# A graph network on one core: straight code on four engines, 17 parked chunks instead of 25, and the dense chunks' root and normalisation one iteration later

### What does this kernel compute?

```python
# x: 50000 x 128; src, dst: 25000 edges, dst ascending; edge_attr: 25000 x 128
def sage(h, Wl, bl, Wr):
    mean = segment_sum(h[src], dst) / maximum(count(dst), 1)
    return mean @ Wl.T + bl + h @ Wr.T
h = relu(sage(x, Wl0, bl0, Wr0)); h = relu(sage(h, Wl1, bl1, Wr1)); h = sage(h, Wl2, bl2, Wr2)
x = layernorm(x + h)
q = (x @ Wq)[src]; k = (x @ Wk)[dst]; v = (x @ Wv)[dst]          # 8 heads of 16
attn = (q * (k + edge_attr @ Wek) * 0.25).sum_per_head() @ W_exp
attn = segment_softmax(attn, src)
agg = segment_sum(attn * (v + edge_attr @ Wev), src)
return layernorm(x + (x @ Wv - agg) @ W_out)
```

### What was edited?

- PE, ACT, DVE and SP run all phases as straight code (`unrolled`) instead of `run`.
- 17 chunks are parked (even, 0 to 32) instead of 25, in another order: in mean1 three ahead, one behind chunks 20 and 36; in mean2 six ahead, one behind chunks 20 and 36; four behind mean2's gathers. Chunks 33 to 48 are all gathered straight. Park stores stand first in an iteration of SP, at lead 13, and also wait for their own earlier store.
- The ring place of a chunk in GX is one further in dst (`in_ring`), and direct gathers signal through `gathered`.
- In dst the look-ups stand two chunks ahead on PE (last in the iteration), one and three on DVE, four on SP. SP's loads of PL for the first five chunks, and of the parked rows of the first eight, stand in the last iterations of mean2.
- In mean1 and mean2, ACT's inverse root stands one iteration later, and so does `bias_y`; DVE's `norm` one later and ahead of `add_x`; SP's `x_store` one later.
- Eight rest loads stand in attend's iteration 43, instead of one in each of 45 to 48.
- Two pairs of semaphores of the start are merged; PE's first transposition waits for the small loads too.

```diff
-EARLY = 4
+EARLY = 8
-    with eng.Fori(0, whole) as j:
-        for u in range(U):
-            for lead, f, _ in stages:
-                f(At(phase, j, u + lead))
+def unrolled(phase, stages, count, middle=None):
...
+    for s in range(-max(lead for lead, _, _ in stages), count):
...
         for lead, f, chunks in stages:
             if 0 <= s + lead < chunks:
-                f(At(phase, (s + lead) // U, (s + lead) % U, to_end and s + lead == chunks - 1))
+                f(At(phase, (s + lead) // U, (s + lead) % U, s + lead == chunks - 1))
...
+        LOADED = 16 * (len(W_FILES) + H + 3)
...
-            first = {"mean1": 0, "mean2": 12}[phase]
-            after = {-1: 3, U - 1: 3} | {k: 1 for k in range(13, NC, 6)}
+            order, at = {}, {"mean1": 0, "mean2": 5, "dst": 13}[phase]
+            for k, n in {"mean1": ((-1, 3), (20, 1), (36, 1)), "mean2": ((-1, 6), (20, 1), (36, 1)), "dst": ((-1, 4),)}[phase]:
...
+        def in_ring(c):
+            return At("dstx", 0, c.index() + 1, per=NC + 1)
...
             def park_store(one):
                 sp.wait_ge(park_in.of(one), park_in.after(one))
                 hold(sp, "sp")
+                sp.wait_ge(park_out.of(one), park_out.free(one))
...
-                        when.setdefault(1 + i if k < 0 else k + i, []).append(one)
+                        when.setdefault(i if k < 0 else k + 9 if phase != "dst" else i, []).append(one)
...
-            unrolled("mean1", [(6, flag_load), (DENSE + 8, first(x_load)), (6, parks_stored("mean1")), (1, prod_store), (DENSE, first(x_store))], NC)
+            unrolled("mean1", [(DENSE + 8, parks_stored("mean1")), (6, flag_load), (DENSE + 8, first(x_load)), (1, prod_store), (DENSE - 1, first(x_store))], NC)
...
             def pl_load(c):
...
+                if c.index() < U:
+                    read = At("mean2", 0, 3 * c.index() + 3)
+                    sp.wait_ge(m_seg.of(read), m_seg.after(read))
+                    sp.wait_ge(m_stored.of(c), m_stored.after(At("mean2", 0, c.index())))
...
-            unrolled("dst", [(11, low_load), (6, parked_load), (4, pl_load)], NC)
+            unrolled("mean2", [(DENSE + 8, parks_stored("mean2")), (6, flag_load), (DENSE + 8, second(x_load)), (1, prod_store), (DENSE - 1, second(x_store)),
+                               (0, early(pl_load, 40, 5)), (0, early(parked_load, 41, U))], NC)
+            added.end(sp, "dense")
+            unrolled("dst", [(6, later(parked_load, U)), (5, later(pl_load, 5)), (5, parks_stored("dst")), (4, low_load)], NC)
...
-                if isinstance(c.j, int) and c.index() >= NC - EARLY:
-                    one = At("rest", 0, c.index() - (NC - EARLY))
+                if c.index() == NC - 6:
                     f_turned.end(sp, "attend")
-                    done = At("attend", 0, one.u)
-                    sp.wait_ge(e_out.of(done), e_out.after(done))
-                    rest_load(one)
+                    for i in range(EARLY):
+                        rest_load(At("rest", 0, i))
...
-            park_gather(parking(NPARK - 1))
+            for one in parks_behind("dst")[-1]:
+                park_gather(one)
...
-            pe.wait_ge(w_loaded, 16 * len(W_FILES))
+            pe.wait_ge(w_loaded, LOADED)
...
-            run(pe, "dst", [(9, look_up), (4, chain_t), (3, chain_1), (2, chain_2), (1, chain_y)], NC)
+            unrolled("dst", [(4, chain_t), (3, chain_1), (2, chain_2), (1, chain_y), (2, look_up)], NC)
...
-                                          (DENSE + 2, dense(keep_2)), (DENSE + 1, dense(inverse_root)), (DENSE + 3, dense(bias_y))], NC)
+                                          (DENSE + 2, dense(keep_2)), (DENSE, dense(inverse_root)), (DENSE + 2, dense(bias_y))], NC)
...
-                    run(dve, f"mean{i}", [(3, mean_seg), (1, mean_scale), (DENSE + 1, dense(add_x)), (DENSE, dense(norm))], NC)
+                    unrolled(f"mean{i}", [(3, mean_seg), (1, mean_scale), (DENSE - 1, dense(norm)), (DENSE + 1, dense(add_x))], NC)
...
-            run(dve, "dst", [(10, look_hot_rows), (9, look_take), (1, add_gathered), (0, norm)], NC)
+            unrolled("dst", [(1, look_take), (1, add_gathered), (3, look_hot_rows), (0, norm)], NC)
```

More of the change, by code:

```diff
@@ L81, in _had @@
                 break
-            had += -(-(chunks - slot) // self.n)
+            had += self._count(chunks, slot, None)
             if name == phase:
@@ L85, in _had, with _count @@
         return had
+    def _count(self, chunks, slot, upto):
+        if isinstance(chunks, list):
+            return len([i for i in chunks if i % self.n == slot and (upto is None or i <= upto)])
+        return -(-(chunks - slot) // self.n)
     def of(self, c):
@@ L92, in after @@
         assert ago % self.n == 0
+        for name, chunks in self.phases:
+            if name == c.phase and isinstance(chunks, list):
+                slot = c.slot(self.n)
+                return (self._had(c.phase, slot, False) + self._count(chunks, slot, c.index()) - ago // self.n + self.credit) * self.by
         return (c.use(self.n) + (self._had(c.phase, c.slot(self.n), False) + 1 - ago // self.n + self.credit)) * self.by
@@ L108, in end @@
             eng.wait_ge(self.sems[slot], (self._had(phase, slot, True) + self.credit) * self.by)
-def run(eng, phase, stages, count, to_end=True, middle=None):
+def unrolled(phase, stages, count, middle=None):
     stages = [(*one, count)[:3] for one in stages]
-    whole = min(chunks - 1 - lead for lead, _, chunks in stages) // U
-    def single(s):
+    for s in range(-max(lead for lead, _, _ in stages), count):
+        if s == 0 and middle:
+            middle()
         for lead, f, chunks in stages:
             if 0 <= s + lead < chunks:
-                f(At(phase, (s + lead) // U, (s + lead) % U, to_end and s + lead == chunks - 1))
[L123 to L126, removed]
-    with eng.Fori(0, whole) as j:
-        for u in range(U):
-            for lead, f, _ in stages:
-                f(At(phase, j, u + lead))
[L131 to L140, removed]
+                f(At(phase, (s + lead) // U, (s + lead) % U, s + lead == chunks - 1))
 def take(ap, start, n):
@@ L371, in gnn_kernel @@
         MEANS = [(f"mean{i}", NC) for i in range(3)]
-        NPARK = -(-NC // 2)
+        NPARK = 17
+        PARKED = [2 * i for i in range(NPARK)]
+        DIRECT = [("dstx", [i + 1 for i in range(NC) if i not in PARKED])]
         PARK = [("park", NPARK)]
@@ L582, in park_store @@
                 hold(sp, "sp")
-                sp.dma_start(parked[one.index()], park[:, one.slot(PARKS), :, :].rearrange("p t d -> p (t d)")).then_inc(park_out.of(one), 48)
+                sp.wait_ge(park_out.of(one), park_out.free(one))
+                sp.dma_start(parked[one.index()], park[:, one.slot(PARKS), :, :].rearrange("p t d -> p (t d)")).then_inc(park_out.of(one), 16)
             def parks_stored(phase):
@@ L649, in rest_load @@
             def rest_load(c):
-                sp.wait_ge(put_free.of(c), put_free.after(c, U))
+                if c.index() >= U:
+                    sp.wait_ge(put_free.of(c), put_free.after(c, U))
+                hold(sp, "sp")
+                sp.wait_ge(e_out.of(c), e_out.after(At("attend", 0, c.index())))
                 hold(sp, "sp")
@@ L939, in look_up @@
                 pe.wait_ge(look_done.of(c), look_done.after(c, 2 if c.phase == "mean0" else 1))
+                if c.phase == "dst" and c.index() == 0:
+                    m_scaled.end(pe, "mean2")
                 if c.phase == "mean0":
@@ L952, in _ @@
                 if i == 0:
-                    run(pe, "mean0", [(LAG + 1, mean_turn), (0, look_up), (LAG, mean_prod)], NC, middle=table_sums)
+                    unrolled("mean0", [(LAG + 1, mean_turn), (0, look_up), (LAG, mean_prod)], NC, middle=table_sums)
                     look_done.end(pe, "mean0")
@@ L1474, in _ @@
                 if i == 0:
-                    run(dve, "mean0", [(LAG + 1, mean_seg), (LAG, mean_scale), (1, look_hot_rows), (0, look_take)], NC,
+                    unrolled("mean0", [(LAG + 1, mean_seg), (LAG, mean_scale), (1, look_hot_rows), (0, look_take)], NC,
                         middle=make_table)
```

115 lines of the change are left out of this document (60 added, 55 removed).

### What did one profiled run look like?

The page is one execution under the profiler, slowest core; times in us unless marked ns, Lnnn a source line. Parts: engine busy times, 40 slices in busy tenths (PEclk is TensorE's granted clock), DMA queues, the critical chain, the costliest instruction groups (busy, mean ns, idle before and its releaser), DMA issues.

```text
span 2538.1 us, 40507 instructions
## 1 busy us (share of the span) xinstructions
PE 1743.3 (69%) x9906; PEld 1246.3 (49%) x9906; DVE 1716.6 (68%) x5656; ACT 1139.1 (45%) x2655; POOL 1755.0 (69%) x1778
## 2 busy tenths in 40 slices
PE   4655666998878988867778756888878877860000
PEld 2325665666645665546656545555555555540000
DVE  7777887787757777756676644989888878870000
ACT  7961111555535555313333325767666666640000
POOL 0037777777777777717777777777777777766776
PEclk7558999999989999878899877999999999985555
DMA  0016766776767576565666624454555545433221
GB/s 23 1 49 151 168 163 164 211 213 178 220 179 206 169 225 194 158 159 147 168 175 167 190 85 135 154 156 152 148 150 156 143 145 152 141 95 114 90 90 51
DMA packets 374366, 370.40 MB, mean 146 GB/s; under 512 B 47379, under 2 KB 289950, under 8 KB 374210
## 3 DMA queue, kind: packets, MB, share of 16 engines
q1 hardware_dynamic: 317762, 259.71, 34.8%
q0 software_dynamic: 56448, 109.10, 16.8%
HBM read 239.45 MB, written 135.79 MB: 148 GB/s over the span
## 4 chain that ended last, share of the span: by engine, by line
POOL 38%; issue 19%; DVE 19%; PE 12%; DMA 5%; ACT 5%; DVEq 1%; SPq 0%; POOLq 0%; ACTq 0%
POOL GX L698 20%; POOL hsrc L698 6%; POOL out_dram L765 6%; POOL park L720 3%; PE bank L948 2%; DMA GX<-in_x_dram,col_i 2%; DVE stats L1372 2%; ACT normed L1042 2%; ACT normed L1043 2%; PE bank L874 2%; POOL x_prime L765 2%; PE bank L795 2%; PE bank L878 1%; DVE hsrc L1523 1%; PE bank L919 1%
## 5 line engine op out<-in xcount | busy, mean ns | idle before, releaser
L698 POOL DMA_INDIRECT GX<-mean_product,lookup x392 | 414.8, 1058 | 119.5 <-issue 118.6
L698 POOL DMA_INDIRECT GX<-in_x_dram,col_i x196 | 186.2, 950 | 210.6 <-issue 209.4
L874 PE MATMUL bank<-h,wt 128*128 128x512 f32 x588 | 308.9, 636 | 1.0 <-ACT h L1056 0.7
L1072 ACT ACTIVATE logv<-mv,eps 128x4 f32<-128x4 f32 x245 | 72.2, 295 | 486.5 <-DVE mv L1377 486.4
L765 POOL DMA_INDIRECT x_prime<-normed,col_i x196 | 197.0, 1005 | 118.9 <-DVE normed L1388 65.9
L765 POOL DMA_INDIRECT out_dram<-XN,col_i x196 | 193.1, 985 | 75.8 <-issue 49.0
L698 POOL DMA_INDIRECT GX<-in_edge_attr_dram,col_i x196 | 187.6, 957 | 61.7 <-issue 59.3
L698 POOL DMA_INDIRECT hsrc<-x_prime,lookup x196 | 188.9, 964 | 59.7 <-issue 59.7
L698 POOL DMA_INDIRECT hsrc<-x_prime,col_i x196 | 185.6, 947 | 59.7 <-issue 59.7
L1410 DVE TENSOR_TENSOR_SCAN seg<-flag,seg,hsrc 128x512 f32<-128x512 bf16 x98 | 126.4, 1290 | 120.2 <-ACT hsrc L1087 116.5
L894 PEld LDWEIGHTS bank<-wt,h 128*128 128x128 f32 x1176 | 151.8, 193 | 49.9 <-issue 48.0
(11 more groups left out here) (219 smaller groups left out, 4621.9 us busy)
## 6 DMA issues: line engine op xcount, KB each, us to landing
mean_product<-prod SPq DMA_DIRECT2D x147, 256.0 KB
hsrc<-mean_product SPq DMA_DIRECT2D x147, 256.0 KB, 4.9
XN<-in_x_dram SPq DMA_DIRECT2D x98, 256.0 KB
x_prime<-normed SPq DMA_DIRECT2D x98, 256.0 KB, 3.3
XN<-x_prime SPq DMA_DIRECT2D x98, 256.0 KB
out_dram<-normed SPq DMA_DIRECT2D x98, 256.0 KB, 2.5
flag<-same_dst_row SPq DMA_DIRECT2D x147, 128.0 KB, 4.5
XN<-low_row SPq DMA_DIRECT2D x98, 128.0 KB
```

Of the source, the lines that this page charges most:

```text
L698: pool.indirect_dma_start(buf[:, c.slot(U), t, :], None, table, bass.IndirectOffsetOnAxis(ap=cols[:, at:at + 1], axis=0)).then_inc(sig.of( ...
L874: last = pe.matmul(psum[:, :], wt[:, T_R[i], :], before[:, c.slot(2), :], start=True, stop=not dst_phase)
```

### What were the times without the change?

| | |
|---|---|
| median of 3 runs | 2539.97 us (2539.64 to 2544.5) |
| the profiled execution | 2539.86 us |
| its span, first to last instruction | 2538.1 us |
| mean granted TensorE clock | 0.853 of full speed |
| busy share of PE, DVE, POOL, ACT | 69%, 68%, 69%, 45% |
| DMA | 370.40 MB, mean 146 GB/s |

### What happened to the run time?

Run time went down by 2.7%.

The changed kernel takes 2471.35 us (median of 4 runs, 2462.96 to 2479.59), the kernel before 2539.8 in the same session: a ratio of 0.9727, 95% interval 0.9692 to 0.9762. Five more runs of the change gave 2470.70 and 0.9725 (0.9712 to 0.9738). The profiled execution of the change is its longest, 2479.59 us, span 2477.8; against the one of before, 2539.86, that is 60.3 us less.

What follows compares the result with a forecast made beforehand. The prediction took POOL's queue to set the end. Its terms, −29 − 17 − 18 − 4 + 8 + 1 = −59, took 2539.86 us to 2481, with a range of 2460 to 2522.

Steps and rivals of the forecast that it cites:

- What bounds it: Whole kernel: POOL's queue sets the end; time can only come from POOL's waits and from gathers longer than 0.95 us.
- Border: Between mean2's last gather and dst's first put: earlier loads and later look-ups shorten POOL's wait, −29 us.
- Rest: Puts of rest: eight loads issued at attend's step 43 remove POOL's three waits, −17 us.
- Holds: Mean1 and mean2: POOL's gathers held by DVE's scan lose less once PE sets the pace, −18 us.
- The even spread of starts: Mean1 and mean2: by the skill's rule alone, half a gap of hold at each of 97 scans, 60 us, +8.
- dst behind its first put: POOL's remaining 11 us of waits for normed in dst: a third goes with six units between gather and put, −4.
- New wait from mean1 to mean2: Six parks ahead of mean2's gathers with four buffers: park 9 waits for park 5's store, +8 us.
- Start: PE's first transposition waits for eleven more small loads, about 6 us later, mostly hidden by ACT's marks: +1 us.
- The pace did not stay: Rival, mean1 and mean2: another wait replaces the root's, pace 5.75 us, hold +18 instead of −18, 2517 us; chance 0.16.
- the border shortened: Rival, before dst: the border keeps its length if another first-chunk load is late, −29 goes, 2510 us; chance 0.03.
- straight code did not stall: Rival, PE and DVE in mean1 and mean2: straight code stalls for its instruction fetch, 2551 us; chance 0.11.
- Attend's back edges: Rival, attend's DVE loop: five back edges of 3.28 us cost the end, −16 without them, 2465 us; chance 0.05.

Runs made afterwards that it cites:

- the second profile: The changed kernel run once more with nothing edited, for the run to run spread: 2470.70 us, profiled span 2466.8.

### Why was the prediction right, and where it was not?

The forecast was 2481, the measured time 2471, and the execution that gave the profile 2479.6. The way was as forecast, and three parts of it were undone one by one: 33 us for the root, 19 for the look-ups, 17 for the rest loads. They add up to 69 of the 71 between the kernel before and the change, but the parts are not independent: the root alone gave 21 in the kernel before. Two parts were never undone in the changed kernel: the straight code, and the 17 parks in their new order.

That the terms came to −60 where −59 was forecast is in part luck. The holds gave 12 us more than forecast and the wait from mean1 to mean2 4 more; dst gave 5 less, the start 3 less, and 6 went to terms that were not forecast. The profiled execution is also the longest of its four, and the 9 us between it and the median of all nine runs stand in no term.

- **What bounds it.** POOL's waits and the lengths of its instructions add up to the span whatever bounds the kernel, so that this sum comes out shows nothing by itself. At the border, in dst and in rest a wait of POOL was undone and the time went with it: there its queue sets the end, as forecast. In mean1 and mean2 of the changed kernel it does not: with less work on PE a chunk took 5.02 instead of 5.24, and POOL's gathers became shorter by as much, although nothing of them was changed. There PE sets the pace, and POOL's longer gathers are its wait in another form. In attend no run tested it.
- **Border.** 55 us behind the last gather were forecast, 55.5 measured (53.4 in the second profile), with both parts (30.5 and 25.0) as worked out. The share given to the early loads fell: undone, they change nothing. And the parks, which my sum took as given, were themselves the wait; behind the gathers they fill it. Two readings of mine were off by little: 1069.75 is the start of the park behind the last gather, which ended at 1069.44, and 28 × 1.25 is 35, not 36 (35.6 measured).
- **Rest.** −17 forecast, −16.7 in the profile, 17 when undone.
- **Holds.** Mechanism right, size off: −18 forecast, −30 measured; 33 when undone, some 28 of it in the lengths of gathers and parks. The term mis-sized is the hold of a chunk: I took 0.35, between the 0.25 of the one row at PE's pace and the 0.54 of before, and it was 0.24 in almost every chunk. The row at the right pace should have been the value, and it could have been worked out: 5.23 less the 4.99 of four gathers is 0.24. So the end of no hold at all (−52) was not to be had at PE's pace either. The 5.7 us that I took for the pace of before was the low end of 5.70 to 6.06.

  As for the Trainium skill's rule ("SBUF — State Buffer", section "Who interferes with whom"), a gather that starts under a scan is held to the scan's end, as it says; that the first to start holds the pair until it ends is not so for the gathers, as 87 of mean1 and mean2 in the changed kernel started ahead of a scan and ran into it, and took 0.94 us in the mean, the scans 1.27 to 1.29. The even spread of starts that I drew from the rule is not there either, since POOL's gathers lock to the scans.
- **dst behind its first put.** The step failed: −4 forecast, +1 measured. Six units between a direct chunk's gather and its put were not enough; one chunk more ahead removed most of the waits.
- **New wait from mean1 to mean2.** It came where forecast, at the fifth of six parks, 3.94 instead of 8:

```profile
712.44 0.94 POOL L731 DMA_INDIRECT park<-in_x_dram,col_i  x1 [0.30 <-issue]
717.32 0.94 POOL L731 DMA_INDIRECT park<-in_x_dram,col_i  x1 [3.94 <-DMA x_at_dst<-park]
```

- **Start.** The cover failed. PE's first transposition in the changed kernel:

```profile
23.48 1.73 PE L808 MATMUL bank<-ident,wraw 128*128 128x128 f32 x7 [23.48 <-DMA b<-in_L_gnn_bl_dram]
```

It was at 16.84, the 6.6 was forecast, but POOL's first gather came 4 us later, not 1. With a semaphore of their own the small loads cost nothing.
- **The total wait for normed** was to be under 30 and is 39.1: the 10 of dst that did not go.
- **The rivals.** The pace did not stay, the border shortened, and straight code did not stall: the change's PE ran 477 to 700 us without a wait. Attend's back edges gave nothing that POOL saw: straight code alone left its attend gathers at 944, 960 and 971 ns, and moved the whole by 4. DVE had four such waits there and not five, 2.82 to 3.28 us and 12.1 together, so the end of −16 was 12 at most; straight code alone has none of them. The Trainium skill ("Runtime: NRT & Kernel Launch", section "Instruction fetch mechanics") has unrolled code avoid such stalls; here they went from an engine that was not the bound. That straight code would give 0 was right for the time of the kernel before, not for its pace, 5.59 instead of 5.70 to 6.06.

### What carries over to other kernels?

A wait before an instruction is the stretch that others need less the queue's own work in it: off-path work moved into that stretch is free, if it stands behind what starts the chain and not ahead of it. Where two engines hand to each other twice in one iteration, one iteration of distance for the second hand-over shortens every iteration without a shorter instruction; it gave 21 us alone here. Undo the parts of a change one by one; a part that changes nothing when undone, as the early loads here, was not the reason. Expect the parts to depend on one another, as the root's 21 us alone and 33 in company do.

### What did the runs show of the hardware that I had not expected?

The hold of a gather under a scan with two operands in SBUF was not a random overlap but settled to the rest of the period: 0.03 at 5.02 us a chunk, 0.24 at 5.24, 0.59 at 5.59, chunk after chunk. POOL's profile then shows no wait, only one gather in four that is longer. The start decides: in mean1 and mean2 of the changed kernel the 82 gathers that started under a scan and were held ended 0.74 to 0.77 us behind the scan's end, and the 87 that started ahead of one and ran into it took 0.95 at most. And straight code scattered more from run to run, 14 us over ten runs against 7 over thirteen, for which these runs show no cause.
